# A compressed-interaction tower in fp32: four more K tiles per chunk as split fp32r products, in a new order

### Which function is being tuned?

```python
for i, (W, b) in enumerate(zip(Ws, bs)):
    Wr = W.reshape(F0, Fk, L)                      # F0 = 39, Fk = 39 or 64, L = 128
    z = jnp.einsum('bfd,bgd->bfgd', x, h)
    cur = jax.nn.relu(jnp.einsum('bfgd,fgl->bld', z, Wr) + b[None, :, None])
    ...                                            # h = cur[:, :64], direct = cur[:, 64:]
z = jnp.concatenate(outs, axis=1).sum(-1)
h = jnp.concatenate([z, dense_ctx], axis=1)        # then 272 -> 512 -> 256 -> 1
```

### Which lines change?

Per chunk, split K tiles go from 26 to 30: layer 1 gets one more S job and layer 2 one more Q job in place of two N jobs, and the order of kinds in both layers is new. The sum over dims of the direct outputs of layers 0 and 1 (r01) moves from the end of layer 2 into layer 1 of the next chunk, with two buffers for r01; ScalarE's roundings and ReLUs, and GpSimd's gathers, are placed anew among the jobs. The diff, without the hunks of GpSimd's body and of the addresses at the end:

```diff
@@ -36,7 +36,7 @@
 
 NAT, DSPLIT, PSPLIT = range(3)
 KINDS = "NSQ"
-EARLY = 3
+EARLY = 4
 RING = (4, 2, 4)
 
 
@@ -52,8 +52,8 @@
 
 
 JOBS = {0: "0N2 2S2 4N2 6N1",
-        1: "0N2 2Q2 4N2 10S2 12Q2 14N2 6Q2 8S2 16N2 18Q2",
-        2: "0N2 2N2 4Q2 6S2 8Q2 10N2 12Q2 14S2 16N2 18Q2"}
+        1: "0N2 2Q2 4N2 10S2 12Q2 14Q2 6S2 8N2 16S2 18Q2",
+        2: "0Q2 2N2 4N2 6Q2 8N2 10S2 12Q2 14Q2 16S2 18Q2"}
 SHIFT_ENDS = (2, 4, T0)
 QUAD_ENDS = (4, 6, TX)
 
@@ -124,9 +124,9 @@
         for k in (DSPLIT, PSPLIT):
             z_hi[k] = [sb(f"z_hi{k}_{i}", [P, 2, CH], F32R) for i in range(RING[k])]
             z_lo[k] = [sb(f"z_lo{k}_{i}", [P, 2, CH], F32R) for i in range(RING[k])]
-        r01 = sb("r01", [P, CH])
+        r01 = [sb(f"r01_{i}", [P, CH]) for i in range(2)]
         r2 = sb("r2", [P, CH])
-        sum01 = sb("sum01", [P, B])
+        sum01 = sb("sum01", [P, BC + B])
         sum2 = sb("sum2", [P, BC + B])
         bias = [sb(f"bias{i}", [P, 1]) for i in range(3)]
 
...
@@ -494,10 +496,14 @@
                                                 bias=bias[layer][g, :])
                 relu.then_inc(h_made[layer], 1)
 
-            def relu_direct0(c):
+            def relu_direct0(c, q):
                 act.wait_ge(r01_used, c + 1)
-                nc.scalar.activation(r01[0:H, :], ps[0][H:P, :], ACT.Relu,
+                nc.scalar.activation(r01[q % 2][0:H, :], ps[0][H:P, :], ACT.Relu,
                                      bias=bias[0][H:P, :]).then_inc(ps_free[0], 1)
+
+            def relu_direct1(q):
+                nc.scalar.activation(r01[q % 2][H:P, :], ps[1][H:P, :], ACT.Relu,
+                                     bias=bias[1][H:P, :]).then_inc(r01_made, 1)
 
             def relu2(c):
                 wait_used(act, jobs2[-1], c)
@@ -527,37 +533,40 @@
                 for q in range(QS):
                     c = i * QS + q
                     end = last and q == QS - 1
-                    relu_direct0(c)
-                    for j in splits1[EARLY:-1]:
-                        split_hi(j, c, q)
+                    split_hi(splits1[4], c, q)
+                    relu_direct0(c, q)
                     if not end:
                         copy_self(c + 1)
-                    split_hi(splits1[-1], c, q)
+                    for j in splits1[5:]:
+                        split_hi(j, c, q)
                     if not end:
                         for j in splits0:
                             split_hi(j, c, q)
                     relu_h(1, jobs1[-1], c)
+                    split_hi(splits2[0], c, q)
                     relu_h_turned(1)
-                    nc.scalar.activation(r01[H:P, :], ps[1][H:P, :], ACT.Relu,
-                                         bias=bias[1][H:P, :]).then_inc(r01_made, 1)
-                    split_hi(splits2[0], c, q)
                     split_hi(splits2[1], c, q)
+                    relu_direct1(q)
                     if end:
                         act.wait_ge(top_in, 8 * 16)
                         for m in range(M1 // P):
                             relu_top(m, hid1[0][:, m, :], bt1, m)
                     split_hi(splits2[2], c, q)
+                    split_hi(splits2[3], c, q)
                     if not end:
                         act.wait_ge(z_made[half2.kind], count(half2, c))
                         relu_h(0, jobs0[-1], c)
-                    for j in splits2[3:]:
+                    for j in splits2[4:]:
                         split_hi(j, c, q)
                     if not end:
                         act.wait_ge(z_made[jobs2[-1].kind], count(jobs2[-1], c))
                         relu_h_turned(0)
-                        for j in early:
+                        for j in early[:2]:
                             split_hi(j, c + 1, q + 1)
                     relu2(c)
+                    if not end:
+                        for j in early[2:]:
+                            split_hi(j, c + 1, q + 1)
 
             blocks(act, body)
 
@@ -579,6 +588,7 @@
             dve.sem_inc(lo_made[DSPLIT], 1)
             dve.sem_inc(r01_used, 1)
             nc.vector.memset(r2[:], 0.0)
+            nc.vector.memset(r01[1][:], 0.0)
             dve.wait_ge(w0_in, 32)
             nc.vector.tensor_tensor(w_all[0:P0, 0:T0, :], w0_a, w0_b, ALU.add).then_inc(w0_made, 1)
 
@@ -605,13 +615,13 @@
                 nc.vector.tensor_tensor(part(z_lo, job, c, q), z_of(job, c, q), part(z_hi, job, c, q).bitcast(F32),
                                         ALU.subtract).then_inc(lo_made[DSPLIT], 1)
 
-            def layer(jobs, c, q, wait_for, late=lambda: None):
+            def layer(jobs, c, q, wait_for, ahead_of={}):
 
                 pending = None
-                for j in jobs:
+                for k, j in enumerate(jobs):
                     wait_for(j)
-                    if j is jobs[-2]:
-                        late()
+                    if k in ahead_of:
+                        ahead_of[k]()
                     assert not (pending and j.kind == DSPLIT)
                     if j.layer == 0:
                         product(j, c, q, x_shift[0:P0, j.t0:j.t0 + j.n, :], self_ps[0:P0])
@@ -658,15 +668,16 @@
                     def sum2_before():
                         sum_dims(sum2, r2, r2_made, c + 1, r2_used, c)
 
-                    def sum01_now():
-                        sum_dims(sum01, r01, r01_made, c + 2, r01_used, c)
-
-                    layer(jobs1, c, q, wait1, sum2_before)
+                    def sum01_before():
+                        sum_dims(sum01, r01[(q + 1) % 2], r01_made, c + 1, r01_used, c)
+
+                    layer(jobs1, c, q, wait1, {7: sum2_before, 8: sum01_before})
                     if not (last and q == QS - 1):
                         layer0(jobs0, c, q, c + 1)
-                    layer(jobs2, c, q, wait2, sum01_now)
+                    layer(jobs2, c, q, wait2)
 
             blocks(dve, body)
+            sum_dims(sum01, r01[(CHUNKS + 1) % 2], r01_made, CHUNKS + 1, r01_used, CHUNKS)
             sum_dims(sum2, r2, r2_made, CHUNKS + 1, r2_used, CHUNKS)
 
 
...
@@ -747,7 +758,8 @@
                         contract(jobs0, c, q, 0, c + 2)
                     else:
                         pe.wait_ge(top_in, 8 * 16)
-                        pe.wait_ge(r2_used, CHUNKS // 2 + 1)
+                        pe.wait_ge(r2_used, CHUNKS // 2 + 2)
+                        pe.wait_ge(r01_used, CHUNKS // 2 + 2)
                         pe.wait_ge(ps0_free, CHUNKS + 1)
                         for m in range(M1 // P):
                             top(m, maps01(0, m) + maps2(0, m))
@@ -756,7 +768,7 @@
             blocks(pe, body)
 
             hidden2_y(0)
-            pe.wait_ge(r01_used, CHUNKS + 1)
+            pe.wait_ge(r01_used, CHUNKS + 2)
             for m in range(M1 // P):
                 top(TOP + m, maps01(1, m), last=False)
             pe.wait_ge(r2_used, CHUNKS + 1)
```

More of the change, by code:

```diff
@@ L425, in body @@
                     more = not (last and q + 3 >= QS)
+                    if more:
+                        gather_rows(c + 3, q + 3)
                     split_lo(lo1[0], c, q)
                     if more:
-                        gather_rows(c + 3, q + 3)
                         gather(q + 3, 0, 1)
@@ L432, in body @@
                     if more:
-                        gather(q + 3, 1, 2)
+                        gather(q + 3, 1, 4)
                     split_lo(lo1[3], c, q)
                     if more:
-                        gather(q + 3, 2, 8)
+                        gather(q + 3, 4, 8)
                     split_lo(lo2[0], c, q)
                     split_lo(lo2[1], c, q)
-                    split_lo(lo2[2], c, q)
                     if more:
                         gather(q + 3, 8, 9)
+                    split_lo(lo2[2], c, q)
                     split_lo(lo2[3], c, q)
+                    split_lo(lo2[4], c, q)
                     if more:
@@ L727, in maps01 @@
                 cols = slice(half_b * CH, (half_b + 1) * CH)
-                return [(wt1[0:DENSE, 2, m * P:(m + 1) * P], dense[:, cols]), (wt1[:, 0, m * P:(m + 1) * P], sum01[:, cols])]
+                return [(wt1[0:DENSE, 2, m * P:(m + 1) * P], dense[:, cols]), (wt1[:, 0, m * P:(m + 1) * P], sum01[:, BC + half_b * CH:BC + (half_b + 1) * CH])]
             def maps2(half_b, m):
```

### What did one profiled run look like?

How to read it: one execution, slowest core, us unless ns; L and a number is a source line. 1 busy time by engine, 2 the same in 40 slices (tenths; PEclk the granted TensorE clock), 3 DMA queues, 4 the chain that set the end, 5 groups by cost and what they waited for, 6 DMA issues and landing times.

```text
span 1250.0 us, 17116 instructions
## 1 busy us (share of the span) xinstructions
PE 1208.3 (97%) x3928; PEld 739.7 (59%) x3928; DVE 1089.1 (87%) x1008; ACT 777.5 (62%) x956; POOL 920.0 (74%) x611
## 2 busy tenths in 40 slices
PE   0799999999999999999999999999999999999998
PEld 0466666666666666666666666666666666666642
DVE  2699999999999999999999999999999999999740
ACT  2466666666666766766666667666666666666542
POOL 7677788778778878777787877778777777854630
PEclk9899999999999999999999999999999999999999
DMA  6886566556555655655566566556655655563100
GB/s 183 176 186 154 120 132 149 117 127 152 129 119 120 152 123 120 151 141 114 118 146 133 117 143 148 119 120 133 142 123 129 150 129 117 125 151 85 37 0 0
DMA packets 114762, 157.07 MB, mean 126 GB/s; under 512 B 80907, under 2 KB 86667, under 8 KB 106262
## 3 DMA queue, kind: packets, MB, share of 16 engines
q1 hardware_dynamic: 103494, 153.88, 53.6%
q0 software_dynamic: 10240, 2.64, 2.3%
q10 hardware_dynamic: 976, 0.06, 0.0%
HBM read 152.63 MB, written 3.87 MB: 125 GB/s over the span
## 4 chain that ended last, share of the span: by engine, by line
PE 92%; DMA 2%; POOL 2%; issue 1%; DVE 1%; SPq 1%; ACT 0%; DVEq 0%; POOLq 0%
PE ps_layer L685 89%; POOL emb L393 2%; PE self_ps L720 1%; DMA x_shift<-x_rows 1%; PE ps_layer L720 1%; DMA emb<-table,rows_all 1%; PE h_straight L720 1%; PE h_turned L720 1%; DVE z_pool L598 0%; DVE z_nat L598 0%; DVE z_ps L598 0%; SPq L307 0%; SPq L301 0%; POOL z_lo L416 0%; SPq L267 0%
## 5 line engine op out<-in xcount | busy, mean ns | idle before, releaser
L416 POOL TENSOR_TENSOR z_lo<-z_pool,z_hi 128x1024 fp32r<-128x1024 f32 x256 | 608.9, 2390 | 192.9 <-ACT z_hi L475 188.0
L685 PE MATMUL ps_layer<-z_nat,w_all 128*128 128x512 f32 (+1 forms) x1344 | 624.2, 596 | 31.6 <-DVE z_nat L598 31.6
L685 PE MATMUL ps_layer<-z_hi,w_hi 128*128 128x512 f32 (+1 forms) x832 | 432.4, 520 | 0.0
L475 ACT ACTIVATE z_hi<-z_pool 128x1024 fp32r<-128x1024 f32 x256 | 270.8, 1058 | 253.6 <-DVE z_pool L598 247.4
L685 PEld LDWEIGHTS ps_layer<-z_nat,w_all 128*128 128x128 f32 (+1 forms) x1344 | 255.3, 190 | 257.6 <-issue 229.9
L393 POOL DMA_INDIRECT emb<-table,rows_now x290 | 276.5, 953 | 85.0 <-issue 51.6
L685 PE MATMUL ps_layer<-z_hi,w_lo 128*128 128x512 f32 (+1 forms) x832 | 328.6, 395 | 0.0
L685 PE MATMUL ps_layer<-z_lo,w_hi 128*128 128x512 f32 (+1 forms) x832 | 262.0, 396 | 3.7 <-DVE z_lo L605 3.2
L598 DVE TENSOR_TENSOR z_nat<-x_quad,h_straight 128x1024 f32<-128x1024 f32 x128 | 153.2, 1218 | 72.1 <-ACT h_straight L486 72.1
L685 PEld LDWEIGHTS ps_layer<-z_hi,w_hi 128*128 128x128 f32 (+1 forms) x832 | 157.2, 189 | 89.3 <-issue 54.1
L685 PEld LDWEIGHTS ps_layer<-z_hi,w_lo 128*128 128x128 f32 (+1 forms) x832 | 157.1, 189 | 86.9 <-issue 61.2
(11 more groups left out here) (46 smaller groups left out, 325.5 us busy)
## 6 DMA issues: line engine op xcount, KB each, us to landing
x_quad<-x_rows SPq DMA_DIRECT2D x256, 256.0 KB, 4.5
x_shift<-x_rows SPq DMA_DIRECT2D x192, 156.0 KB
x_shift<-x_rows SPq DMA_DIRECT2D x96, 234.0 KB
x_quad<-x_rows SPq DMA_DIRECT2D x128, 128.0 KB, 5.7
x_self<-x_rows SPq DMA_DIRECT2D x96, 78.0 KB
emb<-table,rows_now POOLq DMA_INDIRECT x290
x_rows<-emb SPq DMA_DIRECT2D x158, 20.0 KB
w_all<-w SPq DMA_DIRECT2D x2, 1280.0 KB, 9.5
```

What stands on the lines that cost most here:

```text
L416: nc.gpsimd.tensor_tensor(part(z_lo, job, c, q), z_of(job, c, q), part(z_hi, job, c, q).bitcast(F32), ALU.subtract).then_inc(lo_made[PSPLI ...
L475: nc.scalar.activation(part(z_hi, job, c, q), z_of(job, c, q), ACT.Copy).then_inc(hi_made[kind], 1)
L685: return nc.tensor.matmul(ps[bank][:], w[0:rows, at + t, :], v[0:rows, t, :], start=first and j is jobs[0] and t == 0, stop=last and j is ...
```

### How long did it take before?

| | before |
|---|---|
| median of 3 runs | 1253.7 us (1252.62 to 1256.3) |
| profiled execution | 1252.06 us, span 1250.0 us, granted TensorE clock 0.996 |
| TensorE (PE) busy | 1208.3 us, 97% |
| VectorE (DVE) busy | 1089.1 us, 87% |
| GpSimd (POOL) busy | 920.0 us, 74% |
| ScalarE (ACT) busy | 777.5 us, 62% |

### What happened to the run time?

Faster: a run takes 1.2% less time than it did.

The kernel after takes 1239.4 us (median of 4 runs, 1237.5 to 1244.1) beside 1253.3 us for the kernel before (now the median of 4 runs): a gain of 13.9 us, a ratio of 0.988, interval 0.986 to 0.991. The profiled execution took 1239.9 us, span 1238.1 us; between the two profiled spans the gain is 11.9 us.

What follows compares the result with a forecast made beforehand. TensorE was taken as the bound: 0.64 us less per chunk over 32 chunks gives 20 us, of which 17 or 18 were taken off, for 1236 us, range 1231 to 1247.

Steps and rivals of the forecast that it cites:

- TensorE's cost of a tile sets the steady state: Steady state: TensorE stays the bound; two plain pairs becoming split save 0.64 us per chunk, from 36.20 to 35.56 us.
- VectorE is the narrow one: Steady state: VectorE, busy 34.0 us of each 36.20, rises to about 35.2 of 35.56; its added subtractions fill existing waits.
- GpSimd has idle time: Steady state: GpSimd, busy 63.67 of 80 us, has idle time for one more subtraction per chunk.
- Start and tail hardly move: Before and after the steady state: the times of the run's start and tail stay almost unchanged; no size given.
- 2 to 3 us off the 20 for stalls: Whole run: a few TensorE stalls reduce the 20 us saving, so 17 or 18 us come off the time.

### Why was the prediction right?

**TensorE's cost of a tile sets the steady state: right, and it is the main cause.** The prediction read 1.40 us for a split pair of tiles and 1.72 us for a plain one, so two plain pairs per chunk becoming split ones should save 2 x 0.32 = 0.64 us of TensorE's time, with TensorE staying the bound. Measured, a chunk recurs after 35.64 us instead of 36.20 (mean of 28 chunks each), TensorE is busy 80.00 of 80 us in both, and 17.62 us were gained up to layer 1 of the last chunk. In four other kernels TensorE waited for GpSimd in the steady state; with these waits taken off, their chunks come to 35.57 to 35.66 us where 30 tiles are split, the old order among them, and to 36.26 us in the new order with 26. So it is the cheaper tiles that save, not the order. The term was mis-sized by 0.07 to 0.08 us. Some 0.02 of this is reading: averaged over some 100 pairs of the trace before, the distances are 3.113 us for a plain and a split pair and 1.401 us for a split one, which gives 0.62. For the rest no wait of TensorE shows, and its cause is open.

**But neither half of the change gained alone, as tried.** With only the two kinds changed, in the old order and placing, the kernel took 1285.4 us and a chunk 37.27 us; with the new order and placing but 26 split tiles it took 1289.1 us and 37.18 us; both together take 1239.4 us. The cheaper tiles are the gain, and the arrangement is what lets TensorE have it. Other places for the two kinds in the old order weren't tried, and the trial with 26 split tiles also had a gather moved on GpSimd, so that the order by itself loses isn't shown.

**"VectorE is the narrow one", while GpSimd has idle time: this step failed.** VectorE did come to 78.03 of 80 us (34.8 us of a chunk, where 35.2 had been reckoned at most), and with a subtraction more ahead of each its waits shrank: that for the straight h went from 1.91 to 0.66 us, and that for the turned h from 0.47 us to none. But the engine whose lateness TensorE met in the steady state of every kernel that lost there was GpSimd, busy 69.04 of 80 us in the kernel after. It takes its list in order, and its first subtraction of layer 2 ends about 0.2 us before TensorE starts on the result (605.27 and 605.46 us). Two gathers put back ahead of it made the kernel 1263.5 us; ScalarE's rounding for it put back behind the turned h made it 1278.2 us. The idle share of a stretch says nothing of such an edge. The prediction noted that both engines had idle time and looked no further. That the placing left GpSimd just in time was not worked out, and the forecast held because it did; as far as the working goes, this was luck.

That GpSimd is slow at this is in the Trainium skill, "GPSIMD Engine Reference", section 3.1: a two-input elementwise operation takes about 1.96 times as long there as on VectorE. The trace agrees: the subtraction of 128x1024 takes 2394 ns on GpSimd and 1224 ns on VectorE.

**"Start and tail hardly move": wrong for the tail.** From layer 1 of the last chunk to the end the kernel after takes 68.88 us, the one before 63.16. TensorE waited 2.86 instead of 1.76 us for ScalarE's ReLUs of the MLP, because a rounding ahead of them now waits 1.29 us for VectorE's product instead of 0.20, and ran the 10 us behind that at 0.51 of its clock, that is near 1.2 of 2.4 GHz; the two output tiles there took 10.24 instead of 5.83 us. So 17.62 - 5.72 = 11.9 us are left of the gain in the profiled executions (13.9 us by the medians). The prediction had taken 2 to 3 us off the 20 for stalls; about 8 were missing in the profiled executions, some 2 by the mis-sized term and nearly 6 in the tail, for which the prediction had nothing. That the range held it was its width, not its working.

The wait alone is not the cause of the loss. With the ReLUs put ahead of the second of the two roundings that stand there the wait fell to 1.06 us and the clock held, and yet the kernel took 1240.1 us, since in its profile half clock came in the MLP of the second half instead (16.15 us for matmuls that else took 9.55). With the ReLUs put later in the kernel before, its wait rose to 2.92 us and its time to 1261.2 us, with half clock at both places in its profile. That waits ahead of short runs of matmuls lead to the half clock is what the Trainium skill says ("TensorE: Matmul & The Clock Gate", section "HAM oscillation — how this bites in real kernels"), for a loop whose bursts of matmuls are shorter than the waits for transfers between them. At this one wait, for ScalarE, the profiles of all eight kernels agree: half clock followed behind 2.63, 2.63, 2.85, 2.86 and 2.92 us, none behind 1.06, 1.56 and 1.76. The later fall, behind waits of 0.78 us only, isn't explained by it, and what decides its place is open. That it differs between executions of one kernel is likely, though no trace shows it: 13 executions of the kernel before took 1251.4 to 1258.8 us, the three longest at the lowest granted clock, 0.990.

### What carries over to other kernels?

Price a swap of kinds of tiles at the bound engine, by distances of starts over many periods; then follow the slowest feeder's list in order, item by item, to the moment when the bound engine needs each result, since a share of idle time doesn't show a result that is 0.2 us early. Cheaper tiles may lose in an arrangement that doesn't feed them and win in one that does, so a failed trial of one half says little of both. Where a trial loses, take the waits off its period first: what is left tells whether the bound engine's own work became cheaper. In a tail of short matmuls reckon with some microseconds at the half clock, and don't expect a shortened wait to give them back.

### What did the runs show of the hardware that was not expected?

The granted clock can fall to its lower level in a tail in which TensorE is busy most of the time: in the run with the ReLUs put earlier it was 1.00 from 1205 to 1210 us with 4.96 of 5 us busy, and then 0.53 and 0.50 for the next 10 us. With one wait shortened, the stretch of half clock came some 30 us later in that profile, and was no shorter. And a lateness of a feeder of about 1 us need not cost 1 us in every period: with the gathers put back, periods of 35.65 and 37.08 us took turns.
